# Background pieces of a vision-transformer attention kernel: each piece whole in one group of units in place of two halves in two groups

## What was changed

TensorE's function background(i), called at the end of each group, no longer runs the first half of group i's piece and the second half of group i-1's. It runs both halves of group i's piece, in one conditional block with one wait for the bank. The order of the pieces, their matmuls, banks and groups of start stay as they are. Pieces with one tile have no matmul in their first half; for route and gate, everything is in the second.

```diff
                     def background(i):
 
-                        for first in (i, i - 1):
-                            half = i - first
-                            bank = bank_of(first)
-                            if first in a_at:
-                                with pe.If(b < B - 1):
-                                    if half == 0:
-
-                                        pe.wait_ge(o_out[bank], HEADS * b + h + 1 - bank + 1)
-                                        if a_at[first]:
-                                            pe.wait_ge(a_drained, NA * following(b) + a_at[first])
-                                    before_piece(following(b), a_at[first], PO[bank], half)
-                            if first in c_at:
-                                with pe.If(b > 0):
-                                    if half == 0:
-
-                                        pe.wait_ge(o_out[bank], HEADS * b + h + 1 - bank + 1)
-                                        if c_at[first]:
-                                            pe.wait_ge(c_drained, NCP * b + c_at[first])
-                                    after_piece(b, c_at[first], PO[bank], half)
+                        bank = bank_of(i)
+                        if i in a_at:
+                            with pe.If(b < B - 1):
+
+                                pe.wait_ge(o_out[bank], HEADS * b + h + 1 - bank + 1)
+                                if a_at[i]:
+                                    pe.wait_ge(a_drained, NA * following(b) + a_at[i])
+                                for half in range(2):
+                                    before_piece(following(b), a_at[i], PO[bank], half)
+                        if i in c_at:
+                            with pe.If(b > 0):
+
+                                pe.wait_ge(o_out[bank], HEADS * b + h + 1 - bank + 1)
+                                if c_at[i]:
+                                    pe.wait_ge(c_drained, NCP * b + c_at[i])
+                                for half in range(2):
+                                    after_piece(b, c_at[i], PO[bank], half)
```

## What the kernel has to compute

```python
h = concat([cls_tok, cls, patches @ W.T + b])                # (8, 3138, 128)
q, k, v = heads(layernorm(h) @ Wqkv.T + bqkv)                # 8 heads of 16
q, k = rope(q), rope(k)
h = h + (softmax(q @ k.T * SCALE) @ v) @ Wproj.T + bproj
y = layernorm(h)
scores = softmax(mean(y, axis=1) @ Wg + bg)                  # one expert of 16 per image
h = h + scores.max() * (y @ We[scores.argmax()] + be[scores.argmax()])
```

## Baseline

| | before |
|---|---|
| median of three runs | 5363.62 us |
| profiled execution | 5363.15 us |
| its span | 5361.3 us |
| TensorE matmuls busy | 4789.7 us (89%) |
| ScalarE busy | 4602.3 us (86%) |
| VectorE busy | 1300.6 us (24%) |
| mean granted TensorE clock | 0.945 |
| chain that ended last | PE 64%, ACT 19%, issue 9%, DMA 3%, DVE 3% |

### One profiled run, no edit

The page is one execution under the profiler, slowest core; times in us unless marked ns, Lnnn a source line. Parts: engine busy times, 40 slices in busy tenths (PEclk is TensorE's granted clock), DMA queues, the critical chain, the costliest instruction groups (busy, mean ns, idle before and its releaser), DMA issues.

```text
span 5361.3 us, 117031 instructions
## 1 busy us (share of the span) xinstructions
PE 4789.7 (89%) x42756; PEld 2345.9 (44%) x42756; DVE 1300.6 (24%) x2985; ACT 4602.3 (86%) x5018; POOL 42.5 (1%) x76
## 2 busy tenths in 40 slices
PE   3799899989899899998999989999889989899894
PEld 2344344434444444444444444444444434444442
DVE  6104001332113221152212411123211322001025
ACT  0789899989899898998989988899889989799892
POOL 0000000000000000000000000000000000000000
PEclk7899999999999999999999999999999999899996
DMA  3523432352343432343342442433332351332312
GB/s 105 94 38 71 75 44 54 59 118 33 58 70 69 88 51 51 59 82 74 52 69 51 77 90 37 77 58 100 50 57 52 59 118 27 57 58 36 63 28 63
DMA packets 107739, 344.68 MB, mean 64 GB/s; under 512 B 18637, under 2 KB 86680, under 8 KB 86680
## 3 DMA queue, kind: packets, MB, share of 16 engines
q1 hardware_dynamic: 107184, 336.81, 34.9%
HBM read 218.87 MB, written 117.87 MB: 63 GB/s over the span
## 4 chain that ended last, share of the span: by engine, by line
PE 64%; ACT 19%; issue 9%; DMA 3%; DVE 3%; SPq 1%; ACTq 1%; DVEq 0%
PE PO L954 30%; PE S L931 26%; ACT E L519 19%; PE PO L852 2%; DMA BS<-in_b_expert 2%; PE PO L845 1%; PE PO L890 1%; PE PO L840 1%; PE PO L869 1%; PE PO L843 1%; PE PO L876 1%; DVE DX L693 0%; DMA QA<-shift_scratch 0%; ACTq L517 0%; DMA qk_scratch<-PARTS 0%
## 5 line engine op out<-in xcount | busy, mean ns | idle before, releaser
L519 ACT ACTIVATE E<-S 128x1008 f32<-128x1008 f32 x4992 | 4596.2, 1043 | 647.5 <-PE S L931 599.9
L954 PE MATMUL PO<-E,VX 128*32 128x393 f32 (+4 forms) x27136 | 2542.3, 492 | 23.8 <-ACT E L519 13.7
L931 PE MATMUL S<-QA,KA 50*128 50x504 f32 (+28 forms) x13120 | 2013.5, 394 | 342.1 <-issue 148.6
L931 PEld LDWEIGHTS S<-QA,KA 50*128 50x128 f32 x13120 | 1248.2, 188 | 1290.8 <-ACT E L519 826.4
L954 PEld LDWEIGHTS PO<-E,VX 128*32 128x32 f32 x27136 | 773.9, 110 | 1113.6 <-issue 531.9
L755 DVE COPY OB<-PO 128x393 f32<-128x393 f32 x128 | 72.8, 569 | 1369.3 <-PE PO L954 1369.3
L852 PE MATMUL PO<-XNT,WQK 128*128 128x224 f32 x448 | 149.9, 425 | 37.5 <-DVE QB L643 36.9
L643 DVE TENSOR_SCALAR QB<-PO,BQK 128x448 f32<-128x448 f32 (+1 forms) x112 | 76.7, 685 | 355.4 <-PE PO L852 345.9
L693 DVE RECIPROCAL DX<-DX 128x3138 f32<-128x3138 f32 x8 | 158.1, 19765 | 15.0 <-DMA DX<-o_scratch 15.0
L716 DVE TENSOR_TENSOR VRES<-PO,H 128x512 f32<-128x512 f32 (+1 forms) x56 | 35.4, 632 | 479.7 <-PE PO L869 479.7
L852 PEld LDWEIGHTS PO<-XNT,WQK 128*128 128x128 f32 x448 | 73.3, 201 | 143.9 <-issue 96.7
(11 more groups left out here) (80 smaller groups left out, 1167.5 us busy)
## 6 DMA issues: line engine op xcount, KB each, us to landing
QA<-qk_scratch SPq DMA_DIRECT2D x384, 196.1 KB
KA<-qk_scratch SPq DMA_DIRECT2D x384, 196.1 KB
qk_scratch<-PARTS SPq DMA_DIRECT2D x32, 1569.0 KB, 7.0
o_scratch<-OB SPq DMA_DIRECT2D x128, 196.5 KB, 1.9
h_scratch<-H SPq DMA_DIRECT2D x8, 1600.0 KB, 5.3
v_scratch<-VRES SPq DMA_DIRECT2D x8, 1600.0 KB, 5.2
VH<-v_scratch SPq DMA_DIRECT2D x64, 200.0 KB, 17.9
H<-h_scratch SPq DMA_DIRECT2D x8, 1600.0 KB, 15.4
```

The lines of the kernel that those rows point to most:

```text
L519: nc.scalar.activation(E[:, at:at + UW].rearrange("p (n w) -> p n w", w=BW), S[u % SLOTS][:, :, 0:BW], ACT.Exp, scale=SCALE).then_inc(prob ...
L931: last = nc.tensor.matmul(S[u % SLOTS][0:r, n, at:at + w], KA[par][rows_, kt * P:kt * P + r].bitcast(F32R), QA[par][rows_, q0:q0 + w].bitc ...
L954: last = nc.tensor.matmul(PO[half][32 * j:32 * j + 32, to:to + c1 - c0], VX[par][0:r, kt, :], E[0:r, c0 % EW:c0 % EW + c1 - c0], start=kt ...
```

## Measured

Change in run time: +0.61%.

The changed kernel takes 5388.12 us, median of six runs (5379.86 to 5416.41), against 5362.19 us for six runs of the kernel before: a ratio of 1.0061, 95% interval 1.0035 to 1.0088. That is +26 us, slower by 0.6%. The profiled execution of the changed kernel is its longest run, 5416.41 us with a span of 5414.6 us; its mean granted clock is 0.951. The two profiled executions lie 53 us apart, some 27 us more than the medians.

What follows compares the result with a forecast made beforehand. The prediction took TensorE and ScalarE as almost equally full, with three score slots between them. Whole pieces +69 us and the gate's wait +19 sum to +88, less some 10, giving 5440 us, range 5385 to 5490.

Steps and rivals of the forecast that it cites:

- the term of some 10 us taken off for fewer conditional blocks and short halves: Whole kernel: some 10 us off the +88 us, for fewer conditional blocks and halves already short of time in both groups.
- A whole piece costs more than two halves in two groups: Score path groups: moving half a piece lengthens a pair by 0.16 us (query) or 0.21 (tiles), +69 us in all.
- 0.43 us for half a query piece: Groups with query pieces: moving half a piece, one matmul, shifts about 0.43 us of TensorE time from the following group.
- the heavy group: The group that takes the whole query piece: 2.98 + 0.43 = 3.41 us; the other can't fall under ScalarE's 2.72.
- The gate's wait comes one group earlier: Gate piece, waiting for the expert's bias: its wait moves from the second half one group earlier, 7 x 2.7 = +19 us.
- The forecast's way to the other side: Score matmuls' 148.6 us issue idle: if mostly at conditional blocks, half returns; with ScalarE's backlog absorbing, about 5300 us; faster 0.09.

## Afterwards

### Why the forecast had the sign right and three times the size

The forecast was 5440 us, slower by 77 us; measured were 5388 us and +26 us. The time lies just inside the range of 5385 to 5490, but the size is wrong. The main cause of the slowdown is the one forecast, ScalarE running out of scores behind a whole piece: with the head loads cut to 8 columns, which takes the gate's wait and most of the stops out of both kernels, whole pieces cost +66 us. The step that failed is the term of some 10 us taken off for fewer conditional blocks and short halves: some 55 us came back, and where the traces can place them, they came through stops of TensorE's instruction supply that moved.

- **A whole piece costs more than two halves in two groups: right, +69 us forecast, +66 us measured.** In a group with a whole query piece TensorE runs the value products (1.55 us) and the whole piece (1.02 us) between the scores of one set of slots and the next. Only three slots hold scores, so ScalarE stands idle for 0.75 to 0.91 us once per piece, and in the light group TensorE is the one that waits (0.27 us). A pair takes 6.29 us where it took about 5.97. With the small head loads, which take the stops of heads 1, 2 and 4 and the gate's wait inside the loop out of both kernels, whole pieces took 5154.46 us and halves 5088.05.
- **That the two numbers are so close is in part luck.** The forecast took 0.43 us for half a query piece as time added to a group, while its rows show 2.98 - 2.72 = 0.26 us added by a half. It put the heavy group at 3.41 us; measured were 3.6. With the small loads the groups with pieces cost 11.9 us per image, 83 us over seven images, and 2.7 us per image came back at two places that the sum did not have: the jump of the image loop (median 5.55 us with halves, 4.28 with whole pieces) and the branch over a large block in head 5.
- **The gate's wait comes one group earlier: right, +19 us forecast, +15 us measured.** TensorE's wait for the expert's bias rose from 48.7 to 65.2 us in seven waits, and with the gate piece alone put one group later the kernel took 5373.16 us, 15 us less.
- **About 10 us taken off for fewer blocks and short halves: the step that failed.** The two costs make 66 + 15 = 81 us; measured were 26, so some 55 us came back. In the profiled executions, which lie 53 us apart, 28 us came back. Beside the pair with small loads, the change adds 2.9 us less per image in head 1, 2.5 less in head 2, 1.0 less in head 5, and 0.8 more in head 0 and 2.8 more in head 4: 2.8 us less per image, 17 of these 28 us over the six images from the second to the seventh, and by stops that moved; most of the rest lies in the first and the last image. The other 27 us are the distance of the changed kernel's one traced execution, its longest, from the median. No trace shows where they lie; that they are stops as well is likely, since the kernel with the later gate piece differs from it in its profiled execution by stops in heads 0 and 4 too (6.2 us per image), but it is not shown.
- **What these stops are.** TensorE stood idle for 1.35 us between two matmuls with no wait between them, while one block of instructions arrived among transfers that filled 87.4% of the DMA engines' time. With small head loads the DMA engines were 1% busy in a stretch at the start of a head, and the stops of heads 1, 2 and 4 vanished in both kernels. With four never-entered blocks of 32 waits each, which put TensorE's later instructions further on, the stop of head 1 vanished, stops of 5 to 6 us per image came in heads 2, 3 and 6, and the kernel with halves took 41 us more, the one with whole pieces 63 us more. So these stops depend on where in a head the instruction transfers fall and on the loads beside them, and the change, with which 506 fewer instructions are executed (116,525 against 117,031), moved them as a side effect.
- **The rule that bears on it.** The Trainium skill, page "Runtime: NRT & Kernel Launch", section "Instruction fetch mechanics", says that instructions come in blocks of 16 KiB, 256 instructions each, which the sequencer fetches over a DMA queue of its own while it executes, at a cost that is mostly hidden. The traces agree on the size: 402 instruction transfers moved 6.59 MB, 16.4 KB each. They differ on the cost where a block arrives among a head's loads, as in the stop of 1.35 us.
- **A stop costs more than its length.** In the kernel before, after the stop of 1.83 us near 1527 in head 1, the granted clock was 0.52 from 1530.4 to 1537.2, the 1.2 GHz level, against 1.00 from 1515 to 1522. The windows, length and busy time of TensorE first, clock third from the end:

```profile
1530.40:1537.20 6.80, 6.80 (x38) 3.08 (x42) 1.72 (x5) 5.00 (x6) 0.52 (x1) 0.52 0.54 182
1515.00:1522.00 7.00, 7.00 (x72) 3.27 (x71) 2.27 (x8) 6.73 (x9) 0.00 (x0) 1.00 1.03 120
```

TensorE is busy all through both, but has 38 matmuls in the first and 72 in the second. The 5.1 us lost in head 1 are made of both, the stop and the slow stretch behind it.

The forecast's way to the other side was that the 148.6 us of issue time sit mostly at the conditional blocks of the pieces and that half comes back, for about 5300 us. They don't sit there. 122 of the 148.6 us are eight gaps at one branch, over a large block in head 5 that is never entered and that the change leaves alone (median 16.0 us before and after), while the branches at the pieces last 0.068 us in the median. With two blocks for each whole piece, so as many branches as before, the kernel took 5404.91 us, 17 us more than with one, but with overlapping intervals; whether the blocks themselves cost anything stays open.

### What to carry to other kernels

Where two engines are nearly equally full and few slots lie between them, side work is worth spreading thinly: compare the time for which a lump keeps the first engine from filling slots with the work that the other engine has in them. Four blocks that do nothing moved this kernel's time by 41 and 63 us through the place of its instructions, so compare regular groups with regular groups before a half per cent is put down to the change. When idle time names "issue", list the single gaps with their places before deciding what a change can win back: here 122 of 148.6 us stood at one branch that the change didn't touch. And when a piece that waits for a transfer is moved earlier, count the move as wait, in full.

### What the runs showed of the hardware

- Cutting the head loads to 8 columns took 272 us off the kernel before (5.1%), although the loads run beside the computation and TensorE's waits name other things. Of the 37.1 us less per image, 15.1 are in head 5, mostly since the branch over a large never-entered block fell from a median of 16.0 to 4.1 us; 11.6 in heads 0 to 2, in stops of instruction supply and the low clock behind them (mean clock 0.945 against 0.972); and 10.4 in head 7, in the late bias of 0.5 KB (48.7 us in seven waits, against one wait of 3.8 us).
- One branch over a large block took 15.1 to 16.5 us each time in the kernel before, while the branches at the pieces took 0.068 us in the median. The two differ in how far they lead, and the long one became short with small loads; no run changed the block itself.
- The place of instructions, with four branches more per image (6.9 us in all), moved one and the same work by +41 us (interval of the ratio 1.0051 to 1.0097), with the same groups hit in nearly every image.
